# A three-part kernel on one core: VectorE's work moved between the pairs of the causal rounds, and four of the eight groups of the second mixture routed as expert tiles

### What is the reference?

```python
x = x + 0.5 * ffn(layernorm(x))
x = x + causal_attention(layernorm(x))      # 16 heads of 8 channels
x = x + 0.5 * ffn(layernorm(x))
x = x + 0.5 * moe(layernorm(x))             # the first mixture
x = x + focus_attention(x)                  # 3 iterations
x = x + 0.5 * moe(layernorm(x))             # the second mixture

def moe(x):                                 # 8 experts, 128 -> 256 -> 128, two of them count for a token
    logits = x @ Wr + br
    topk_w, topk_idx = jax.lax.top_k(logits, 2)
    topk_w = jax.nn.softmax(topk_w, axis=-1)
    gate = jnp.sum(jax.nn.one_hot(topk_idx, 8) * topk_w[..., None], axis=1)
    h = jax.nn.relu(jnp.einsum('th,ehf->etf', x, W1) + b1[:, None, :])
    y = jnp.einsum('etf,efh->eth', h, W2) + b2[:, None, :]
    return jnp.einsum('te,eth->th', gate, y)
```

### Which lines change?

In the causal rounds of VectorE the same pieces stand between other pairs: `longest`, `middle_norm`, `mix_inputs`, `front_norm` and `back_norm` are moved, and `causal_normalise` is split in two, `causal_weights` and the rest. Some semaphores are merged, which frees a number of them.

In the second mixture the groups 0, 1, 2 and 7 are computed as before. Groups 3 to 6 form two chunks of 1024 tokens. For each chunk VectorE ranks the experts of each token, PE counts ahead of each token how many chose the same expert, and each of the 2048 token-expert pairs gets a slot in one of 23 tiles of 128 slots, so that each tile belongs to one expert. GpSimd scatters the normed rows to a DRAM buffer by slot (16 indirect DMAs a chunk), the tiles come back four at a time and are transposed by PE, each tile goes through its own expert alone, with weights addressed by a register that PE, ScalarE and VectorE each load for each tile, and the outputs go to DRAM and are gathered back by token (16 indirect DMAs a chunk). VectorE adds the two rows of each token times their weights. The norms and ranks of the four chosen groups run between the experts of dense groups 0 to 2. The gather and the adding of the second chunk run beside dense group 7. The slot buffers are filled with zeros earlier, ahead of the focus stage.

```diff
@@ -25,6 +25,14 @@
 NG = B // GB
 HG = 4
 VW = 32
+CB = 4
+CT = CB * NT
+AHEAD = 3
+NC = (NG - AHEAD) // 2
+ND = NG + AHEAD + 1
+SLOTS = 2 * CT + EXP - 1
+QT = 4
+QUADS = (SLOTS + QT - 1) // QT
 MIN_SIZE, MAX_ITER = 64, 3
 UP_WIN, DOWN_WIN, UP_DIFF, DOWN_DIFF = 1.1, 0.9, 0.05, 0.001
...
@@ -240,6 +279,9 @@
 
         scr_q = nc.dram_tensor("scr_q", (2, 3, PLANE), BF16, kind="Internal").ap()
         scr_k = nc.dram_tensor("scr_k", (B, 3 * PLANE), BF16, kind="Internal").ap()
+        scr_b = nc.dram_tensor("scr_b", (3, EXP * C), BF16, kind="Internal").ap()
+        slots_in = [nc.dram_tensor(f"slots_in{i}", (QUADS * QT * P, C), F32, kind="Internal").ap() for i in range(NC)]
+        slots_out = [nc.dram_tensor(f"slots_out{i}", (QUADS * QT * P, C), F32, kind="Internal").ap() for i in range(NC)]
         scr_m = nc.dram_tensor("scr_m", (2, 3, 2 * H * T), BF16, kind="Internal").ap()
...
+        def tile_bank(j):
+
+            return (ps_q[:, 0, :], ps_q[:, 1, :], ps_k[:, 0, :], ps_m[:, 0, :])[j % 4]
+
+        def normed_rows(f):
+
+            return normed[f - 1] if f else y2
 
         def any_path(eng, fast, general):
...
+            def load_quad(c, q):
+                k = c * QUADS + q
+                if k >= 2:
+                    sp.wait_ge(sem("M_gt"), past("M_gt", k - 1))
+                n = in_quad(q)
+                sp.dma_start(xs[:, k % 2, 0:n, :],
+                             slots_in[c].rearrange("(q p t) c -> q p t c", p=P, t=QT)[q][:, 0:n, :])\
+                  .then_inc(sem(f"tile_in_{k % 2}"), 16)
+
+            def store_quad(c, q):
+                k = c * QUADS + q
+                sp.wait_ge(sem("M_comb"), past("M_comb", k + 1))
+                sp.dma_start(slots_out[c].rearrange("(q p t) c -> q p t c", p=P, t=QT)[q], ys[:, k % 2, :, :]).then_inc(sem(f"tile_out_{k % 2}"), 16)
+
+            load_quad(0, 1)
+            results(2)
+            for c in range(NC):
+                for q in range(QUADS):
+                    if q + 2 < QUADS:
+                        load_quad(c, q + 2)
+                    elif c + 1 < NC:
+                        if q + 2 == QUADS:
+                            sent(c + 1)
+                        load_quad(c + 1, q + 2 - QUADS)
+                    store_quad(c, q)
+            for g in range(AHEAD, NG):
+                results(g)
+            sp.wait_ge(sem("near_x_in_stored"), LOTS["near_x_in_stored"] + 16 * (NC + 3 + NG))
...
+            def send(c):
+                pool.wait_ge(sem("D_slots"), c * 2 + 2)
+                if c == 0:
+                    pool.wait_ge(sem("near_x_in_stored"), LOTS["near_x_in_stored"] + 16 * (NC + 3))
+                for t in range(CT):
+                    for k in range(2):
+                        pool.indirect_dma_start(
+                            slots_in[c], bass.IndirectOffsetOnAxis(ap=slot_no[c][:, k, t:t + 1], axis=0),
+                            normed_rows(c * 2 + t // GT)[:, t % GT, :], None).then_inc(sem(f"sent_{c % 2}"), 16)
+
+            def fetch(c, w):
+                j = c * (CT // 2) + w
+                if w == 0:
+                    for i in range(2):
+                        pool.wait_ge(sem(f"tile_out_{i}"), (c + 1) * QUADS // 2 * 16)
+                if c:
+                    pool.wait_ge(sem("M_gate"), past("M_gate", (j - CT // 2 + 1) * 2))
+                for t in range(2 * w, 2 * w + 2):
+                    for k in range(2):
+                        pool.indirect_dma_start(
+                            y_back[:, t, k, :], None, slots_out[c],
+                            bass.IndirectOffsetOnAxis(ap=slot_no[c][:, k, t:t + 1], axis=0))\
+                            .then_inc(sem(f"back_{w}"), 16)
+
+            for c in range(NC):
+                send(c)
+            for c in range(NC):
+                for w in range(CT // 2):
...
+            def quad_rows(c, q):
+                k = c * QUADS + q
+                n = in_quad(q) * P
+                act.wait_ge(sem("M_gt"), past("M_gt", k + 1))
+                copy(xt[:, k % 2, 0:n], ps_k[:, 1, 0:n]).then_inc(sem("M_gtc"), 1)
+
+            def tile_relu(c, i):
+                j = c * SLOTS + i
+                e = act.value_load(expert[c][0:1, i:i + 1], min_val=0, max_val=EXP - 1)
+                act.wait_ge(sem("M_h"), past("M_h", j + 1))
+                for f in range(NF):
+                    last = act.activation(h_chan[:, j % 4, f, :], tile_bank(j)[:, f * P:(f + 1) * P],
+                                          ACT.Relu, bias=b1_t[:, bass.ds(e * NF + f, 1)])
+                last.then_inc(sem("M_relu"), 1)
...
+
+            for g in range(AHEAD):
+                mixture(g, g % 2, NG, False, more=ahead)
+            for c in range(NC):
+                for i in range(SLOTS):
+                    if i == 0:
+                        act.wait_ge(sem("D_slots"), c * 2 + 1)
+                    tile_relu(c, i)
+                    if i % QT == 1 and i // QT + 1 < QUADS:
+                        quad_rows(c, i // QT + 1)
+                    if i == SLOTS - 3 and c + 1 < NC:
+                        quad_rows(c + 1, 0)
+            mixture(AHEAD, AHEAD % 2, NG, False, more=ahead)
 
...
+            def quad_rows(c, q):
+                k = c * QUADS + q
+                pe.wait_ge(sem(f"tile_in_{k % 2}"), (k // 2 + 1 + (k + 1) % 2) * 16)
+                if k:
+                    pe.wait_ge(sem("M_gtc"), past("M_gtc", k))
+                else:
+                    pe.wait_ge(sem("M_relu"), past("M_relu", 0))
+                for t in range(in_quad(q)):
+                    last = tr(ps_k[:, 1, t * P:(t + 1) * P], xs[:, k % 2, t, :])
+                last.then_inc(sem("M_gt"), 1)
+
+            def tile_owner(c, i):
+                return pe.value_load(expert[c][0:1, i:i + 1], min_val=0, max_val=EXP - 1)
+
+            def tile_hidden(c, i):
+                j, k, t = c * SLOTS + i, c * QUADS + i // QT, i % QT
+                pe.wait_ge(sem("M_relu"), past("M_relu", max(j - 3, 0)))
+                if t == 0:
+                    pe.wait_ge(sem("M_gtc"), past("M_gtc", k + 1))
+                pe.wait_ge(sem("M_acc"), past("M_acc", j + 1))
+                for f in range(NF):
+                    last = mm(tile_bank(j)[:, f * P:(f + 1) * P], w_now[:, j % 4, f * P:(f + 1) * P],
+                              xt[:, k % 2, t * P:(t + 1) * P], start=True, stop=True)
+                last.then_inc(sem("M_h"), 1)
+
+            def tile_out(c, i, e):
+                j, k, t = c * SLOTS + i, c * QUADS + i // QT, i % QT
+                if t == 0:
+                    pe.wait_ge(sem("M_comb"), past("M_comb", max(k - 1, 0)))
+                to = ps_o[:, k % 2, t * P:(t + 1) * P]
+                mm(to, ones_b[0:3, 0:P], b2_rows[:, bass.ds(e, 1), :].rearrange("p e c -> p (e c)"), start=True, stop=False)
+                pe.wait_ge(sem("M_relu"), past("M_relu", j + 1))
+                for f in range(NF):
+                    last = mm(to, h_chan[:, j % 4, f, :], w2[:, bass.ds(e * NF + f, 1), :].rearrange("p e c -> p (e c)"),
+                              start=False, stop=f == NF - 1)
+                if i % QT == in_quad(i // QT) - 1:
+                    last.then_inc(sem("M_out"), 1)
+                mixture(g, g % 2, NG, False, more=ahead)
+            pe.wait_ge(sem("D_slots"), 1)
+            at = []
+            for i in range(3):
+                at.append(tile_owner(0, i))
+                tile_hidden(0, i)
+            for c in range(NC):
+                for i in range(SLOTS):
+                    if i % QT == 0 and i // QT + 1 < QUADS:
+                        quad_rows(c, i // QT + 1)
+                    if i == SLOTS - 4 and c + 1 < NC:
+                        quad_rows(c + 1, 0)
+                    if i + 3 < SLOTS:
+                        at.append(tile_owner(c, i + 3))
+                        tile_hidden(c, i + 3)
+                    elif c + 1 < NC:
+                        if i + 3 == SLOTS:
+                            pe.wait_ge(sem("D_slots"), c * 2 + 3)
+                        at.append(tile_owner(c + 1, i + 3 - SLOTS))
+                        tile_hidden(c + 1, i + 3 - SLOTS)
+                    tile_out(c, i, at[c * SLOTS + i])
+            mixture(AHEAD, AHEAD % 2, NG, False, more=ahead)
 
...
@@ -2155,8 +2517,8 @@
                 stt(o_tok[:, t, :, :], vs[:, t, :, :], LOW, o[:, :, 0:HD], ALU.mult, ALU.add)\
                     .then_inc(sem("fast_o_read"), 1)
 
-            def causal_normalise(b):
-                s = Steps("A_step", b * 6, 6)
+            def causal_weights(b):
+                s = Steps("A_step", b * 6, 3)
                 dve.wait_ge(sem("max_exps"), b + 1)
                 dve.wait_ge(sem("fast_o_read"), b * NT + NT + 1)
                 s(stt(s_u[:, :, :], emax[:, :, :], DEN_EPS, s_sum[:, :, :], ALU.mult, ALU.add))
@@ -2164,6 +2526,9 @@
                 hold()
                 s(ts(s_du[:, :, :], s_u[:, :, :], P_EPS, None, ALU.mult))
```

(154 more changed lines are left out.)

373 lines of the change are left out of this document (301 added, 72 removed).

### What does the profiler show before the change?

The page is one execution under the profiler, slowest core; times in us unless marked ns, Lnnn a source line. Parts: engine busy times, 40 slices in busy tenths (PEclk is TensorE's granted clock), DMA queues, the critical chain, the costliest instruction groups (busy, mean ns, idle before and its releaser), DMA issues. The chain is left out here.

```text
span 1576.3 us, 37449 instructions
## 1 busy us (share of the span) xinstructions
PE 1410.5 (89%) x11945; PEld 971.6 (62%) x11945; DVE 1015.7 (64%) x3293; ACT 876.0 (56%) x1559; POOL 434.1 (28%) x713
## 2 busy tenths in 40 slices
PE   4788888887779999999799989998899998999998
PEld 3566666665547777776455555555555555777776
DVE  3688888877736767677555556566666665545553
ACT  3566776675424434344577767677666663434333
POOL 5356656654300001012233322333222220000000
PEclk9799999999879999999999989999899998999999
DMA  5232232133000000003445544454444440000000
GB/s 144 71 82 68 56 77 76 49 76 81 1 2 1 11 11 10 11 14 77 117 117 130 127 111 121 109 137 115 101 117 116 117 106 3 7 8 13 7 7 14
DMA packets 63467, 103.04 MB, mean 65 GB/s; under 512 B 7910, under 2 KB 52862, under 8 KB 54142
## 3 DMA queue, kind: packets, MB, share of 16 engines
q1 hardware_dynamic: 63358, 101.73, 25.6%
HBM read 80.60 MB, written 20.97 MB: 64 GB/s over the span
## 5 line engine op out<-in xcount | busy, mean ns | idle before, releaser
L1683 PEld LDWEIGHTS ps_o<-w,e_buf 128*128 128x128 f32 x2048 | 243.6, 193 | 21.6 <-issue 19.6
L1162 ACT ACTIVATE e_buf<-ps_q 128x1024 f32<-128x1024 f32 x192 | 196.3, 1022 | 104.8 <-PE ps_q L1804 104.5
L1683 PE MATMUL ps_o<-w,e_buf 128*128 128x128 f32 x2048 | 253.0, 278 | 0.0
L2396 DVE SCALAR_TENSOR_TENSOR e_buf<-ps_o,gate,e_buf 128x128 f32<-128x128 f32 x512 | 144.1, 345 | 120.2 <-PE ps_o L1683 118.5
L1815 PE MATMUL ps_o<-e_buf,v_st 128*32 128x256 f32 x3072 | 211.7, 395 | 4.1 <-POOL v_st L791 3.7
L1162 ACT ACTIVATE e_buf<-ps_k 128x1024 f32<-128x1024 f32 x192 | 195.5, 1018 | 18.8 <-PE ps_k L1804 16.9
L1094 ACT ACTIVATE e_buf<-ps_q,b_t 128x512 f32<-128x512 f32 x128 | 87.5, 686 | 148.5 <-PE ps_q L1675 146.7
L1094 ACT ACTIVATE e_buf<-ps_k,b_t 128x512 f32<-128x512 f32 x128 | 87.0, 686 | 133.8 <-PE ps_k L1675 132.3
L2135 DVE TENSOR_REDUCE mx<-ps_q 128x3 f32<-128x384 f32 x256 | 130.5, 549 | 41.0 <-PE ps_q L1391 40.6
L2628 DVE COPY o_sb<-ps_o 128x256 f32<-128x256 f32 x192 | 80.9, 422 | 111.1 <-PE ps_o L1815 66.8
L996 ACT ACTIVATE e_buf<-ps_k 128x768 f32<-128x768 f32 x128 | 103.0, 804 | 61.6 <-PE ps_k L1402 60.1
(11 more groups left out here) (327 smaller groups left out, 2584.0 us busy)
## 6 DMA issues: line engine op xcount, KB each, us to landing
q_st<-scr_q SPq DMA_DIRECT2D x64, 576.0 KB
k_st<-scr_k SPq DMA_DIRECT2D x192, 192.0 KB
scr_q<-parts SPq DMA_DIRECT2D x64, 192.0 KB, 2.1
scr_k<-parts SPq DMA_DIRECT2D x84, 64.0 KB
out_dram<-x SPq DMA_DIRECT2D x8, 256.0 KB, 2.3
w<-in_L_ffn_W_dram SPq DMA_DIRECT2D x1, 1024.0 KB
scr_k<-mix SPq DMA_DIRECT2D x12, 64.0 KB
x<-in_L_attn_x_dram SPq DMA_DIRECT2D x1, 384.0 KB, 3.5
```

The lines of the kernel that those rows point to most:

```text
L1162: act.activation(e_buf[g % 2][:, hp * 2 % HG:hp * 2 % HG + 2, :], (ps_q, ps_k)[hp % 2][:, :, :], ACT.Exp).then_inc(sem("fast_exp"), 1)
L1683: last = mm(ps_o[:, e % 2, t * P:(t + 1) * P], h_sb[e % 2][:, f, t * P:(t + 1) * P], w2[:, e * NF + f, :], start=f == 0, stop=f == NF - 1)
L2396: last = stt(acc[u][:, t, :], ps_o[:, e % 2, t * P:(t + 1) * P], gate[u][:, t, e:e + 1], acc[u][:, t, :], ALU.mult, ALU.add)
```

### How fast was the old version?

| | before |
|---|---|
| median of 3 executions | 1573.41 us (1573.18 to 1575.87) |
| the profiled execution | 1578.05 us, its span 1576.3 us |
| PE matmul busy | 1410.5 us (89%) |
| DVE busy | 1015.7 us (64%) |
| ACT busy | 876.0 us (56%) |
| POOL busy | 434.1 us (28%) |

### Faster or slower?

| | before | after |
|---|---|---|
| median | 1573.30 us (1571.36 to 1575.87, 4 executions) | 1537.02 us (1531.91 to 1538.05, 4 executions) |
| the profiled execution, its span | 1578.05 us, 1576.3 us | 1536.57 us, 1534.8 us |
| PE matmul busy | 1410.5 us (89%) | 1361.5 us (89%) |
| POOL busy | 434.1 us (28%) | 499.0 us (33%) |

The account below looks back on a forecast made before the run. PE was taken as the bound in the second mixture, with neither engine full in the causal rounds. Gains of 28 us in the mixture and 7 in the causal rounds gave 1573.4 - 35 = 1538 us, range 1520 to 1564.

Parts of the forecast that it names:

- 28 us to the mixture: Second mixture: net gain of 28 us, from 124 removed less 74, 6, 3, 8 and 5 us put back.
- 7 us to the causal rounds: Causal rounds: more evenly placed VectorE pieces save 7 of the 31 us PE waited for VectorE's maxima.
- 1.6 us for a tile: Second mixture: each of 46 expert tiles takes 1.6 us, about 1.2 us of it PE's work; 74 us in all.
- 5 us at the edges of the two chunks: Second mixture: 5 us lost at chunk edges, for the scatters and the last gather beside dense group 7.
- an allowance for the registers: Expert tiles: three engines load the expert into a register and address by it, unpriced; 1.6 us taken against PE's 1.2.
- The strongest slower case: Expert tiles: register loads and waits make a tile 3.0 us, tiles 138 us, kernel 1602 us; chance of slower 0.10.
- 6 us for the fronts: Second mixture: the fronts of the four chosen groups add 6 us to PE.
- 3 for the counting: Second mixture: the counting of positions adds 3 us to PE.
- 8 for stalls: Three dense groups: VectorE's extra ranks, about 40 us of short operations, with stalls between the experts, cost 8 us.

### Why the forecast total was right, and some of its terms were not

**The main cause.** The kernel got faster because PE, full in the second mixture before and after, has less to do there. Four dense groups at 30.6 us each, 122.6 us, became 46 expert tiles in 68.5 us. With the extra 14.3 us in the dense groups, which carry the routing, and 0.8 us off the last group, that is 40.6 us in the two traces, out of 41.5 us between the two spans. Over all traces, the time from the last value product of the stage ahead to the last store was 260.9 and 261.8 us with the dense mixture and 216.3 to 221.1 us in six kernels with the tiles. With the new mixture alone, and VectorE's old causal order, the kernel took 1538.69 us where the one before took 1577.99 (ratio 0.977); with the new causal order alone it took 1579.86 (ratio 1.001). The prediction said 1538 us and 1537.02 was measured, but this agreement is partly luck: it gave 28 us to the mixture and 7 us to the causal rounds, and the traces show 41 and 0. Luck helped once more: the medians of the first measurement lie 36 us apart, near the 35 us of the forecast, and the profiled spans 41.5.

**The tiles: right mechanism, term too large.** The prediction took 1.6 us for a tile, 74 us for 46, plus 5 us at the edges of the two chunks. Its own rows gave 1.2 us of PE, and the other 0.4 us was an allowance for the registers that hold the tile's expert. Measured: 68.5 us with all edges, and 63.8 us, 1.39 us a tile, when one stall of PE was removed by letting VectorE add gathered rows later. With the expert of each tile made a constant, so that no engine loads a register, the tiles still took 67.7 us, and four of them without a stall 5.42 us as before: no cost of the loads is seen. The trace shows why. On PE's sequencer a load took 304 ns and the address arithmetic behind it 151 ns, 0.46 us, while a tile's products last 1.25 us, and the last load started at 1496.5 us, 4 us ahead of the last tile's output products at 1500.72. The Trainium skill, in "DMA: Bandwidth & Descriptors", section "Latency and other measured facts", gives about 600 ns as the floor of a `tensor_load`; here half of that was measured, so the measurement decides. The strongest slower case, 3.0 us a tile and 1602 us, rested on these loads standing in the path, and that did not happen.

**The edges of the chunks: a like size, in another place.** 5 us were forecast for the scatters and for the last gather beside dense group 7. There nothing was lost: no wait of PE for the scatters stands in the trace, and group 7 took 0.8 us less than before. What was lost was a stall in the second chunk, behind the first chunk's gather. With VectorE adding the first chunk's gathered rows one to three tiles later, the tiles took 63.8 us instead of the 65.8 to 68.5 us of the four kernels that had the tile code of the change, so it was worth 2.0 to 4.7 us. The chain is this. VectorE waits 2.0 us for the first gather, so it copies four tiles' outputs late. The store waits for the copy, the load of the next rows is queued behind that store, and PE runs dry for 2.9 us and then works at half clock. The load's own 5.1 us, slow beside the gathers, may be a part of it. VectorE was busy for 6.38 of 20 us in the tile stage and still stopped PE, because the copy stands behind the wait for the gather in its program.

**The routing in the dense groups: nearly right.** 6 us for the fronts, 3 for the counting and 8 for stalls were forecast, 17 in all; the three dense groups took 14.3 us more (4.9, 7.1 and 2.3). PE's waits for VectorE's ranks and logits in them sum to 4.6 us in the trace, so the stalls were the part taken too large.

**The causal rounds: wrong.** The prediction took 7 of the 31 us that PE waited for the row maxima, since the pieces would be spread more evenly. The wait did fall, to 11.1 us, and nothing came of it, because another was born: PE transposes the normalised attention output at a fixed place of the round, that output is now finished one pair of heads later, and PE waited 17.8 us for it. All of PE's waits between 80 and 420 us sum to 43.4 us before and 44.8 us after. The step that failed is to take one named wait as the gain without asking which other waits the same engine's order holds. Making just that piece early again shows that the exchange goes both ways: its wait vanished, the wait for the maxima rose to 36.2 us, and the kernel took 1543.69 us, not less. The table holds the profiled executions; kernels with the same causal order differ in it by up to 3.4 us.

| VectorE's causal order | last masking of scores starts (us, profiled) | PE's waits, 80 to 420 us |
|---|---|---|
| old (before; the new mixture alone) | 419.7; 423.1 | 43.4; 44.4 |
| new (after; the new order alone; experts constant; rows added later) | 420.0; 420.8; 421.7; 421.5 | 44.8; 43.7; 46.3; 46.3 |
| new, normalisation early | 428.1 | 50.7 |
| new, 0.67 us a round less work in the normalisation | 416.7 | 39.6 |

**What stays open.** Leaving out about 11 us of VectorE's work in the normalisation gave 3 us in the trace, no more than two kernels with equal causal code differ by, and 9 us by ratios whose intervals overlap, so it is not shown that VectorE's total limits a round. PE's busy time and its waits together fill the stage (294 and 45 of 340 us), and with that work left out a lower granted clock, 0.93 against 0.94, took a part of what the waits gave. How much of a round is PE's own work, how much its clock and how much the order of the two engines was not separated.

### What carries over to other kernels?

Price routed work by the engine that is full: count its records a tile from rows of the same shape, here 1.2 us of PE by rows against 1.39 measured, and do not add the sequencer's loads where they run ahead of longer products, as these did. When pieces of an in-order engine are moved, add up all waits that its results end on the full engine, not the largest: here the sum stayed (43.4 and 44.8 us) and so did the time, and where it rose to 50.7 us the stage ended 8 us later. In a stage with a full engine, keep a rarely ready input (a gather) away from the in-order engine's next urgent copy.

### What did the hardware show that was not expected?

PE's clock in the causal rounds falls to half although PE never stops for long. In the timeline of the changed kernel PE waited 0.99 us for the maxima and 0.89 us for the sums of the attention output (L2517) between 143 and 148 us, and the stretch from 146 to 150 us shows a granted clock of 0.59, that is a part of it at 1.2 GHz and the rest at 2.4. At 266 us the same happened behind waits of 0.71 and 0.89 us. The length of a wait does not tell it alone: in the 24 us ahead of that place, with waits of 0.89 and 1.32 us in them, the clock was 1.00 throughout:

```profile
242.00:266.00 24.00, 19.82 (x206) 14.89 (x205) 20.73 (x60) 16.97 (x42) 15.24 (x22) 1.00 0.26 66
266.00:270.00 4.00, 4.00 (x29) 2.61 (x30) 2.45 (x11) 1.38 (x5) 1.73 (x3) 0.57 0.29 82
...
146.00:150.00 4.00, 3.11 (x16) 2.26 (x13) 3.26 (x12) 0.81 (x1) 2.51 (x3) 0.59 0.16 51
```

The wait that went with no fall, and the one ahead of the fall at 266 us:

```profile
249.31 0.44 PE L1558 MATMUL ps_m<-ident,o_tok 128*128 128x128 f32 x2 [1.32 <-DVE o_tok L2541]
...
265.90 0.92 PE L1558 MATMUL ps_m<-ident,o_sb 128*128 128x128 f32 x4 [0.89 <-DVE o_tok L2517]
```

Such stretches came back every 22 to 48 us in the changed kernel and every 16 to 76 us in the one before, and the clock missing from 1.00, summed over 80 to 420 us, was 18.8 us before and 18.7 us after. It is not the same for one order in every execution: with the old order and the new mixture it was 22.2 us. The Trainium skill, in "TensorE: Matmul & The Clock Gate", section "What's actually happening", says that the slow clock is the default and activity releases it; the rows agree, with 4.00 us of work in 4.00 us at 0.57 just behind the waits and 1.00 after it.

A gather of 128 rows of 512 B took GpSimd 0.94 us to issue (up to 1.06), and sixteen in a row came every 1.25 us, so the gathers of a chunk took 20 us. Dense group 7 had room for them: it took 29.8 us, against 30.6 us for a group before.
